# Expert gates on the inputs instead of the outputs, attention with queries on the partitions, in a fused convolution, attention and expert kernel

## The edit

The gates move from the outputs of the experts to their inputs. The gate rows are transposed (with the three rounded parts used for the bias), stored to DRAM, and read back by DMA as one row spread over all 128 partitions (`gb`, 512 KB for each expert and image). VectorE multiplies the transposed normalised tokens `zT` by it (`zg`, a ring of three), and PE runs one full float32 matmul per half and expert that sums all eight experts, the bias and `t1` (a transpose that accumulates) in one PSUM tile. GpSimd's trees and additions are gone. Attention's stationary operand is now a 128 x 128 tile of the softmax matrix and the moving one is 128 columns of `u`, so that its result has tokens on the partitions; the copy to SBUF and the transpose back are gone. The router is a full float32 matmul. The order on every engine is new, with loads four images ahead and stores three behind.

```diff
                 def attend(g, k):
-                    for h in range(NH):
-                        m = mm(half(ps_att, h), u[g.par][:, k, :], half(s1[k % RING], h),
-                               start=(k == 0), stop=(k == T - 1))
+                    for t in range(T):
+                        m = mm(tile(ps_att, t), tile(s1[k % RING], t), u[g.par][:, k, :],
+                               start=(k == 0 and t % TPH == 0), stop=(k == T - 1), skip_group_check=True)
                     m.then_inc(s_att_ps, 1)
...
-                def ffn(g, t):
-                    pe.wait_ge(s_zlo, NH * g.n + NH)
-                    pe.wait_ge(s_prod, T * g.n + t)
+                def expert(g, e):
+                    pe.wait_ge(s_zg, E * g.n + e + 1)
+                    if e == 0:
+                        pe.wait_ge(s_outc, NH * g.n)
                     for h in range(NH):
-                        mm(half(ps_ffn, h), tile(zhi, t), half(ewhi, h), start=True, stop=False)
-                        mm(half(ps_ffn, h), tile(zhi, t), half(ewlo, h), start=False, stop=False)
-                        m = mm(half(ps_ffn, h), tile(zlo, t), half(ewhi, h), start=False, stop=True)
+                        m = mm(half(ps_ffn, h), ew[:, e, :], half(zg[e % ZG_RING], h),
+                               start=(e == 0), stop=(e == E - 1), skip_group_check=True)
                     m.then_inc(s_ffn_ps, 1)
+                def expert_bias(g):
+                    pe.wait_ge(s_gt, 2 * NH * g.n + 2 * NH)
+                    for h in range(NH):
+                        m = mm(half(ps_ffn, h), ebs[:], half(g24t, h), start=False, stop=False, skip_group_check=True)
+                    m.then_inc(s_bias_ps, 1)
+                def add_t1(g, h):
+                    pe.wait_ge(s_t1, NH * g.n + h + 1)
+                    for t in of_half(h):
+                        m = mm(tile(ps_ffn, t), t1[g.par][:, t, :], ident[:], start=False, stop=False,
+                               is_transpose=True, skip_group_check=True)
+                    m.then_inc(s_t1_ps, 1)
...
-                def gate_experts(g, t):
-                    V.tensor_tensor(prod[t % 2][:].rearrange("p (e c) -> p e c", e=E),
-                                    ps_ffn[:].rearrange("p (e c) -> p e c", e=E),
-                                    gate[:, t, :].unsqueeze(2).to_broadcast([P, E, C]),
-                                    ALU.mult).then_inc(s_prod, 1)
+                def gate_tokens(g, e):
+                    dve.wait_ge(s_spread[e], 16 * g.n + 16)
+                    dve.wait_ge(s_zT, NH * g.n + NH)
+                    dve.wait_ge(s_ffn_ps, slot_free(g, e, ZG_RING))
+                    V.tensor_tensor(zg[e % ZG_RING][:], zT[g.par][:], gb[e % GB_RING][:], ALU.mult).then_inc(s_zg, 1)
...
+                def spread_gates(g, e):
+                    if e == 0:
+                        sp.wait_ge(s_rows, 16 * g.n + 16)
+                    sp.wait_ge(s_zg, slot_free(g, e, GB_RING))
+                    sp.dma_start(gb[e % GB_RING][:],
+                                 gate_rows[g.par][e:e + 1, :].to_broadcast([P, HW])).then_inc(s_spread[e], 16)
...
-                def expert_tree(g, t):
-                    p = prod[t % 2]
-                    pool.wait_ge(s_prod, T * g.n + t + 1)
-                    for k in range(TREE):
-                        n = E * C >> (k + 1)
-                        add(p[:, 0:n], p[:, 0:n], p[:, n:2 * n], ALU.add).then_inc(s_tree, 1)
-                        pool.wait_ge(s_tree, TREE * (T * g.n + t) + k + 1)
-                def expert_add(g, t):
-                    pool.wait_ge(s_t1b, NH * g.n + NH)
-                    add(t1[g.par][:, t, :], t1[g.par][:, t, :], prod[t % 2][:, 0:C], ALU.add).then_inc(s_t2, 1)
```

More of the change, by code:

```diff
@@ L72, in iterations @@
 def iterations(eng, images, run):
[L75 to L78, removed]
+    begin = BEHIND + 3
+    pairs = (images - AHEAD - begin) // 2
+    for i in range(-AHEAD, begin):
         run(Iteration(0, i, images))
@@ L82, in iterations @@
         run(Iteration(pair, begin + 1, images))
-    for i in range(begin + 2 * pairs, last):
+    for i in range(begin + 2 * pairs, images + BEHIND):
         run(Iteration(0, i, images))
@@ L147, in build @@
         l1st = sb("l1st", [P, T, 6])
-        l1mv = [sb(f"l1mv_{p}", [P, T, 2]) for p in range(2)]
+        l1mv = sb("l1mv", [P, T, 2])
         l1ve = sb("l1ve", [P, T])
@@ L186, in build @@
         l3nb = sb("l3nb", [P, T])
[L187 to L193, removed]
+        zT = [sb(f"zT_{p}", [P, HW]) for p in range(2)]
         lg = sb("lg", [P, T, E])
@@ L294, in build @@
         s_loaded = [sem(f"s_loaded{p}") for p in range(2)]
+        s_spread = [sem(f"s_spread{e}") for e in range(E)]
         block = ctx.enter_context(nc.Block())
@@ L311, in rows, with wide, slot_free @@
             return ap.rearrange("p (r w) -> p r w", w=W)
+        def wide(ap):
+            return ap.unsqueeze(2).to_broadcast([P, T, E])
         CONST_LOADS = 12
-        WSPLIT = 10
-        GMEAN, GATE, FIRST_SCALES, L3, LOGITS = 3, 10, 3, 2, 2
-        TREE = 3
+        WSPLIT = 8
+        def slot_free(g, e, ring):
+            last = e - ring if e >= ring else max(i for i in range(E) if i % ring == e) - E
+            return count(E * g.n + last + 1)
         def count(value):
@@ L340, in run, with load, store, store_gates @@
             def run(it):
[L341 to L345, removed]
-                    for h in range(NH):
-                        sp.wait_ge(s_outc, NH * q.n + h + 1)
-                        sp.dma_start(half(dram(out, it, q), h), half(outc, h)).then_inc(s_stored[h], 16)
+                next4, past2, past3 = (it.image(d) for d in (4, -2, -3))
+                def load(g):
+                    if it.static and g.n == 0:
+                        return
+                    sp.wait_ge(s_x1c, count(NH * (g.n - 2) + NH))
+                    sp.dma_start(xc[g.par][:], dram(x, it, g)).then_inc(s_loaded[g.par], 16)
+                def store(g):
+                    for h in range(NH):
+                        sp.wait_ge(s_outc, NH * g.n + h + 1)
+                        sp.dma_start(half(dram(out, it, g), h), half(outc, h)).then_inc(s_stored[h], 16)
+                def store_gates(g):
+                    sp.wait_ge(s_gt, 2 * NH * g.n + 2 * NH)
+                    sp.dma_start(gate_rows[g.par], grow[GATE_ROW:GATE_ROW + E, :]).then_inc(s_rows, 16)
+                def spread_gates(g, e):
[4 more added lines that the diff above has]
+                                 gate_rows[g.par][e:e + 1, :].to_broadcast([P, HW])).then_inc(s_spread[e], 16)
+                if past3:
+                    spread_gates(past3, 6)
+                    spread_gates(past3, 7)
+                if past2:
+                    store_gates(past2)
+                    spread_gates(past2, 0)
+                    spread_gates(past2, 1)
+                    spread_gates(past2, 2)
+                    spread_gates(past2, 3)
+                    spread_gates(past2, 4)
+                if next4:
+                    load(next4)
+                if past3:
+                    store(past3)
+                if past2:
+                    spread_gates(past2, 5)
             iterations(sp, NB, run)
@@ L447, in misc_xneg, with misc_router @@
+                def misc_router(g):
                     nonlocal reader
-                    pe.wait_ge(s_xneg, NH * w.n + h + 1)
+                    pe.wait_ge(s_zT, NH * g.n + NH)
                     pe.wait_ge(*reader)
-                    reader = (s_yv, NH * w.n + h + 1)
-                    transposes(lambda t: tile(xneg, t), h).then_inc(s_xnegt_ps, 1)
-                def misc_z(h):
+                    reader = (s_lg, g.n + 1)
+                    for t in range(T):
+                        m = mm(ps_misc[:, E * t:E * t + E], tile(zT[g.par], t), rw[:], start=True, stop=True)
+                    m.then_inc(s_logit_ps, 1)
@@ L454, in misc_z, with misc_gmean @@
+                def misc_gmean(g):
                     nonlocal reader
-                    pe.wait_ge(s_z_tokens, NH * o.n + h + 1)
+                    pe.wait_ge(s_gmv, g.n + 1)
                     pe.wait_ge(*reader)
[L457 to L466, removed]
@@ new lines, in run @@
+                if next1:
+                    sim(next1, 5)
+                if now:
+                    attend(now, 3)
+                if next2:
+                    conv(next2, 1, 0, 9)
+                if next1:
+                    sim(next1, 6)
+                if past1:
+                    misc_z(past1, 0)
+                if next2:
+                    conv(next2, 1, 9, 18)
+                if past1:
+                    misc_z(past1, 1)
+                if next2:
+                    conv(next2, 1, 18, 27)
+                    misc_x1(next2, 0)
@@ new lines, in run @@
+                if next1:
+                    sim(next1, 7)
+                if next2:
+                    misc_x1(next2, 1)
+                if past2:
```

(172 more changed lines are left out.)

983 lines of the change are left out of this document (375 added, 608 removed).

## The computation

```python
x = x + conv3x3(groupnorm(x)) + bias              # per image
t = tokens(x)                                     # 1024 x 128
xn = ln(t) / norm(ln(t))
sim = softmax(xn @ xn.T / 0.5, axis=-1)
sim = sim + softmax(sim, axis=-2)
t = t + layernorm(ln(t) - 0.1 * sim @ ln(t)) * ln_weight + ln_bias
z = ln(t)
p, i = top_k(softmax(z @ router_w + router_b), 2) # p then divided by its sum
t = t + sum_k p[k] * (z @ expert_w[i[k]] + expert_b[i[k]])
```

## Baseline

| | |
|---|---|
| time, median of 3 runs | 2343.41 us (2340.46 to 2344.3) |
| profiled execution | 2341.11 us, its span 2339.1 us |
| busy, share of the span | PE 1991.1 us (85%), VectorE 2058.7 us (88%), ScalarE 1128.1 us (48%), GpSimd 1419.8 us (61%) |
| PE waits for the gate product (L421 for VectorE L1073) | 132.1 us in all |
| VectorE, gate product, 128x1024, x256 | 310.9 us busy, mean 1214 ns |
| VectorE, low part of z (L1109) and gated bias (L1067), x64 each | 43.9 and 43.2 us |
| GpSimd, three steps of the tree (L841) and the addition onto t (L847) | 906.9 and 121.5 us |
| first start of the group statistics after 638 us, and last | 638.1 and 1935.3 us, 19 images apart |
| DMA, mean | 15 GB/s |

### Its profile

How to read it: one execution, slowest core, us unless ns; L and a number is a source line. 1 busy time by engine, 2 the same in 40 slices (tenths; PEclk the granted TensorE clock), 3 DMA queues, 4 the chain that set the end, 5 groups by cost and what they waited for, 6 DMA issues and landing times. The chain is left out here.

```text
span 2339.1 us, 32940 instructions
## 1 busy us (share of the span) xinstructions
PE 1991.1 (85%) x8512; PEld 1386.0 (59%) x8512; DVE 2058.7 (88%) x5226; ACT 1128.1 (48%) x2305; POOL 1419.8 (61%) x1351
## 2 busy tenths in 40 slices
PE   4799889899888988988889898888989888977656
PEld 3566666666666666666666666666666666654334
DVE  3378999999999999999999999999999999998863
ACT  1455545545555554555555454555545455554220
POOL 1123667667666666666666666666666666766555
PEclk9999999999999999999999999999999999999876
DMA  1000000000000000000000000000000000000000
GB/s 52 18 10 10 14 14 19 10 18 18 18 14 14 18 10 18 18 18 14 14 18 9 18 18 18 14 14 18 10 18 18 18 14 5 10 10 10 10 9 18
DMA packets 15454, 36.17 MB, mean 15 GB/s; under 512 B 2256, under 2 KB 2792, under 8 KB 15336
## 3 DMA queue, kind: packets, MB, share of 16 engines
q1 hardware_dynamic: 15336, 35.02, 4.1%
HBM read 18.24 MB, written 16.78 MB: 15 GB/s over the span
## 5 line engine op out<-in xcount | busy, mean ns | idle before, releaser
L841 POOL TENSOR_TENSOR prod<-prod 128x512 f32<-128x512 f32 (+2 forms) x768 | 906.9, 1181 | 222.2 <-DVE prod L1073 182.0
L412 PE MATMUL ps_att<-s,u 128*128 128x512 f32 x1024 | 491.6, 603 | 0.0
L649 ACT ACTIVATE es<-ps_sim 128x1024 f32<-128x1024 f32 x256 | 261.0, 1019 | 353.1 <-PE ps_sim L388 353.1
L655 ACT ACTIVATE fx<-s 128x1024 f32<-128x1024 f32 x256 | 271.1, 1059 | 281.5 <-DVE s L974 281.5
L982 DVE SCALAR_TENSOR_TENSOR s<-fx,ci,s 128x1024 f32<-128x1024 f32 x256 | 395.1, 1543 | 9.1
L1073 DVE TENSOR_TENSOR prod<-ps_ffn,gate 128x1024 f32<-128x1024 f32 x256 | 310.9, 1214 | 55.2 <-PE ps_ffn L423 35.6
L974 DVE TENSOR_TENSOR s<-es,rbc 128x1024 f32<-128x1024 f32 x256 | 352.8, 1379 | 0.3 <-ACT rbc L661 0.3
L421 PE MATMUL ps_ffn<-ewhi,zhi 128*128 128x512 f32 x512 | 239.7, 468 | 132.1 <-DVE prod L1073 132.1
L412 PEld LDWEIGHTS ps_att<-s,u 128*128 128x128 f32 x1024 | 188.9, 195 | 140.6 <-issue 127.7
L386 PE MATMUL ps_sim<-xnhi 128*128 128x512 f32 x512 | 250.6, 489 | 13.3 <-ACT es L649 13.3
L400 PE MATMUL ps_conv<-gnhi,cwhi 128*128 128x512 f32 x576 | 247.1, 429 | 12.1 <-issue 10.7
(11 more groups left out here) (118 smaller groups left out, 3600.8 us busy)
## 6 DMA issues: line engine op xcount, KB each, us to landing
xc<-x SPq DMA_DIRECT2D x32, 512.0 KB, 3.2
out<-yv SPq DMA_DIRECT2D x64, 256.0 KB, 2.0
es<-conv_w SPq DMA_DIRECT2D x1, 576.0 KB
es<-expert_w SPq DMA_DIRECT2D x1, 512.0 KB
ident<-identity SPq DMA_DIRECT2D x1, 64.0 KB
gmat<-group_mean SPq DMA_DIRECT2D x1, 64.0 KB
lnw<-ln_w SPq DMA_DIRECT2D x1, 64.0 KB
lnb<-ln_b SPq DMA_DIRECT2D x1, 64.0 KB
```

Of the source, the lines that this page charges most:

```text
L412: m = mm(half(ps_att, h), u[g.par][:, k, :], half(s1[k % RING], h), start=(k == 0), stop=(k == T - 1))
L649: nc.scalar.activation(es[:, t, :], ps_sim[:], ACT.Exp, scale=INV_TEMP, accum_out=rsum[c.par][:, t:t + 1]).then_inc(s_e_tile, 1)
L655: nc.scalar.activation(fx[t % 2][:], s1[t % RING][:], ACT.Exp, accum_out=csum[g.par][:, t:t + 1]).then_inc(s_f_tile, 1)
L841: add(p[:, 0:n], p[:, 0:n], p[:, n:2 * n], ALU.add).then_inc(s_tree, 1)
```

## Timing with the edit

The edit saved 9.8% of the run time.

The kernel after takes 2111.86 us, median of 4 (2108.17 to 2112.53), beside 2341.93 us of the kernel before in the same comparison: a ratio of 0.9017 with a 95% interval of 0.9001 to 0.9032, 230 us less.

What follows compares the result with a forecast made beforehand. VectorE was taken to bound the kernel before, TensorE the one after at 65.7 us an image. 2.6 us gained 32 times (83 us) plus 25 from the drain take 2343 to about 2235 us, range 2130 to 2340.

Steps and rivals of the forecast that it cites:

- VectorE falls from 64.3 to 53 to 57 us an image: VectorE's work an image falls from 64.3 to 53 to 57 us, so that it stops being the limit.
- The reading of the two neighbouring lines: One shape takes 788 and 348 ns in neighbouring VectorE lines: contention with GpSimd's adding trees, 3.5 us an image.
- A full float32 instruction of 512 columns: On TensorE one such matmul instruction costs 0.43 us, a rounded one 0.23 us.
- TensorE's work rises from 60.7 to 63.7 us an image: TensorE's work an image: 60.7 plus 2.8 for experts, plus 1.6 for attention, less 1.4 saved, is 63.7 us.
- Attention in short instructions: On TensorE 128 matmuls of 128 columns at about 0.12 us replace 32 long ones: 1.6 us more an image.
- The experts were priced 2.8 us dearer: On TensorE the experts go from 48 instructions at 0.23 us to 32 at 0.43: 2.8 us more an image.
- the 1.4 us of savings: On TensorE, dropping the attention sum's transposes back and the short bias matmuls saves about 1.4 us an image.
- TensorE keeps 2 us of waits an image: TensorE still waits 2 us an image, which with 63.7 us of work makes 65.7 us.
- The ends of the run: The drain, where GpSimd's trees filled much of the last 200 us, gives some 25 us more.
- The strongest way to the slow side: Short attention matmuls' weight loads not hidden: 0.2 us a pair, 10 us more an image, about 2500 us; slower had 0.13.

## Review

### Why the prediction was wrong: the direction and the cause held, TensorE's work was priced too high

Main cause. Most of the 230 us come from GpSimd's additions for the experts being gone. In the kernel before they lengthened VectorE's instructions (one 128x128 shape took 788 ns, and 345 ns without them), and VectorE made TensorE wait 7.6 us in every 68.3 us image; after, TensorE waits 0.6 us in 61.6.

Kernels that lie between the two divide the gain, by their ratios to the kernel before. With the additions cut to one column in the kernel before, and nothing else touched, it took 2226.7 us: 121 of the 230 us. With two small VectorE operations cut to 8 columns as well (the low part of z and the gated bias, 2.7 us an image, which the change drops) it took 2183.7 us: 40 more. With GpSimd's additions gone altogether it took 2130.6 us: 49 more. The last 20 are all the rest of the change together. The 95% intervals of these ratios are 4 to 8 us to either side. So the additions stand for 170 of the 230 us when they are taken away in this order, in two ways. The long additions lengthened VectorE's work: 64.3 us an image before, 58.4 with one column. And they were a link that other engines waited for: when the one-column additions went, VectorE's work stayed (56.6 and 56.4 us an image) and TensorE's waits fell from 3.8 to 2.0 us. How much of the first 121 us is the shorter link was not measured. One run has the first way alone: with as many columns of GpSimd additions put back into the kernel after, on a buffer that nobody reads, it took 2308.9 us, by the ratios 192 us more, and its images came 68.3 us apart, as in the kernel before.

Step by step:

- VectorE falls from 64.3 to 53 to 57 us an image and stops being the limit: it did, with 53.6 measured. The reading of the two neighbouring lines, 788 and 348 ns for one shape, as contention with GpSimd was right as well: with the additions cut to one column the first took 345 ns. They gave back 3.6 us an image, and the two 1024-wide softmax lines, 1543 and 1379 ns before and 1285 and 1228 after, another 3.4.
- A full float32 instruction of 512 columns costs 0.43 us: it did, four of them take 1.72 us in the kernel after too.
- TensorE's work rises from 60.7 to 63.7 us an image: wrong, and the step that failed. It measured 61.0, which is 2.7 us an image or 86 us less. Two things were too high. The start was: the old kernel's matmuls, 266 an image and unchanged, count 60.7 us busy in the kernel before and 59.5 in the kernel without GpSimd's additions, which has fewer waits, so 1.2 of the 60.7 us were not the price of the matmuls. And the rise was, 1.5 us from there instead of 3.0. Attention in short instructions was priced 1.6 us dearer; with the long instructions put back into the kernel after, it was faster by 14 us, 0.4 an image. The experts were priced 2.8 us dearer (32 at 0.43 less 48 at 0.23 is 2.7), but where the six rounded instructions of an expert step do not follow attention's long ones, the first costs more: in the trace before, six took 1.48 us (from 1008.11 to 1009.59 us), so about 12 us an image and not 11.0, and the rise to 8 x 1.72 = 13.8 is some 2 us. With these two and the 1.4 us of savings as forecast the rise would be 1.0; the other 0.5 was not taken apart.
- TensorE keeps 2 us of waits an image: too many. It measured 0.6 us, another 45 us.
- The ends of the run give 25 us: 16 were measured. 86 + 45 less 9 make the 122 us between 2235 and 2112, to rounding.
- The strongest way to the slow side, weight loads not hidden at 0.2 us a pair, about 2500 us: did not come; a pair costs 0.106 us. The 0.11 us behind the price of 0.12 was read from matmuls of 8 and 16 columns, so that it also held for 128 columns was luck. The sum of this rival was too low as well: 128 pairs at 0.08 us more are 10.2 us an image, which on top of 2235 us give some 2560.

What of the gain belongs to the rest of the change? Moving the gates to the inputs is what lets the additions go, since TensorE sums the experts in PSUM. The new order, the broken round trip and the other matmul formats are together worth 20 us of the 230. In steady state the old kernel without the additions and the two small operations is as fast (61.5 us an image): its TensorE works 1.5 us less and waits 1.4 us more. Whether the order, the broken round trip or the 2.8 us less of VectorE's work saves that waiting was not separated. The order does have a share in VectorE's work: one long addition of GpSimd that both kernels have (128x1024, 2.4 us) lengthened 29 of 256 scaled softmax tiles from some 1.2 us to between 3.0 and 3.3 us in the old order, and one in the new.

The Trainium skill, page "SBUF — State Buffer", section "Who interferes with whom", says that a VectorE instruction with two SBUF inputs contends with a GpSimd instruction that reads SBUF, and that one with at most one SBUF input, outside the 2-port perf modes, does not. This case's traces agree. The old gate product has its experts' outputs in PSUM and took 1214 ns beside the full trees, 1215 beside one-column additions and 1210 beside none. The new one has both inputs in SBUF and took 1219 ns in the kernel after, where GpSimd is busy 20% of a steady stretch, but 1369 ns with the additions put back.

### What to carry to other kernels

Before you count GpSimd's work as free because GpSimd is not the limit, compare one VectorE shape at two places of the trace: 788 ns here and 348 ns there is the price of the neighbour, and it is paid by whoever waits for VectorE. Work that TensorE can sum in PSUM costs less than its own instructions suggest, if it silences such a neighbour. Look at the longest instructions of a line before you explain its mean: here 16 of 256 made 1396 ns out of 1285. And price matmuls by the distance of starts over a whole group, with its first instruction and the one behind it, not by the smallest distance in it.

### What the runs showed of the hardware that was not expected

One long addition on GpSimd costs VectorE more than many short ones. In the kernel before with one-column additions, 80 summed softmax tiles ran beside such an addition (346 ns each) and took 1283 to 1311 ns, as good as undisturbed. The 128x1024 addition x1b, 2.4 us on GpSimd, is another matter. 16 summed tiles started while it ran and took 2215 to 3122 ns, and 12 scaled tiles took 3395 to 3398 ns where 1215 is usual: 54 of the 56 us that the two kinds of tile still lost. The start decided: each of these 28 ended 1.08 us after the end of x1b, whenever it had started, as if it had stood until then. Twelve summed tiles that had started 0.14 to 0.18 us ahead of x1b took 1285 ns, and x1b took about 3.35 us instead of 2.4. For GpSimd itself narrowing pays less than the columns suggest: the step of 512 columns took 1841 ns, a step of one column 346 ns.

Pauses of TensorE can cost more than their length. The windows view of the kernel before with one-column additions (the columns are those of the earlier trace rows):

```profile
1105.00:1110.00 5.00, 3.80 (x15) 2.41 (x13) 3.10 (x5) 4.32 (x12) 0.78 (x4) 1.00 0.01 3
1110.00:1115.00 5.00, 4.58 (x26) 3.85 (x27) 4.25 (x9) 1.25 (x3) 2.08 (x5) 1.00 0.09 21
1115.00:1120.00 5.00, 2.30 (x11) 1.77 (x10) 4.87 (x3) 1.66 (x3) 2.11 (x2) 0.81 0.22 85
1120.00:1125.00 5.00, 5.00 (x14) 2.93 (x13) 3.18 (x4) 2.75 (x5) 0.54 (x3) 0.50 0.00 0
1125.00:1130.00 5.00, 5.00 (x18) 4.31 (x19) 3.09 (x32) 0.21 (x1) 0.00 (x0) 0.50 0.00 0
```

TensorE was busy 3.80, 4.58 and 2.30 of 5 us; then the granted clock was 0.50 for at least ten microseconds, 1.2 GHz instead of 2.4, and in them it ran 14 and 18 instructions; the stretches of 5 us with TensorE fully busy at 1.00 in the 100 us before held 19 to 27, of mixed kinds. Over 400 to 1700 us the mean granted clock was 0.97 in that kernel, 0.98 with the additions put back into the kernel after, and 1.00 in the kernel after. TensorE's work an image was 61.2 us in the first (1217.38/1300 x 65.4), against 60.7 in the kernel before and 59.5 in the kernel without the additions, which ran the same matmuls at 1.00. With the additions put back into the kernel after it was 63.1 against 61.0 us. The clock is a likely part of why putting them back cost 192 us where 88 were expected; its share was not measured by itself.
